# Causal attention with a mixture of experts behind it: the first pass over 66 rows, the products with V in two blocks a group, and the second pass masked in PSUM by TensorE

**Profiler page.** The page is one execution under the profiler, slowest core; times in us unless marked ns, Lnnn a source line. Parts: engine busy times, 40 slices in busy tenths (PEclk is TensorE's granted clock), DMA queues, the critical chain, the costliest instruction groups (busy, mean ns, idle before and its releaser), DMA issues. The chain is left out here.

```text
span 584.4 us, 10810 instructions
## 1 busy us (share of the span) xinstructions
PE 457.5 (78%) x3583; PEld 270.5 (46%) x3587; DVE 279.7 (48%) x630; ACT 220.2 (38%) x368; POOL 253.1 (43%) x303
## 2 busy tenths in 40 slices
PE   3998999999999999997568340399989989999300
PEld 1652223333333333332457330278878878878200
DVE  2637445555555555551598866133323323333195
ACT  3540444445555555457233230022222222223235
POOL 2000234444444444445147776445555545553150
PEclk9995558888888888888985555599999999999755
DMA  8797024342324343222425420122222222221344
GB/s 294 246 297 218 1 73 110 74 109 73 108 73 127 86 123 89 85 73 74 144 74 109 107 74 0 47 65 82 74 64 80 72 72 72 73 72 56 135 179 144
DMA packets 47460, 60.33 MB, mean 103 GB/s; under 512 B 5876, under 2 KB 36996, under 8 KB 47428
## 3 DMA queue, kind: packets, MB, share of 16 engines
q1 hardware_dynamic: 41860, 47.52, 27.8%
q0 software_dynamic: 5568, 12.37, 7.0%
HBM read 40.80 MB, written 18.90 MB: 102 GB/s over the span
## 5 line engine op out<-in xcount | busy, mean ns | idle before, releaser
L705 DVE TENSOR_REDUCE m<-ps 128x1 f32<-128x512 f32 (+3 forms) x176 | 107.8, 638 | 86.2 <-PE ps L982 84.2
L578 ACT ACTIVATE w<-ps 128x1024 f32<-128x1024 f32 (+1 forms) x96 | 84.8, 885 | 109.7 <-PE ps L1000 109.7
L457 POOL TENSOR_SCALAR_AFFINE_SELECT w<-w 128x256 f32<-128x256 f32 (+1 forms) x96 | 46.3, 482 | 173.5 <-ACT w L578 172.5
L1134 PE MATMUL ps<-hold_q,w 128*128 128x128 bf16 x1128 | 91.6, 225 | 0.0
L1134 PEld LDWEIGHTS ps<-hold_q,w 128*128 x1128 | 76.5, 99 | 10.9 <-issue 0.7
L880 DVE TENSOR_TENSOR wqkv<-wqkv 128x512 bf16<-128x512 f32 x47 | 32.6, 694 | 93.2 <-ACT wqkv L628 93.2
L507 POOL DMA_INDIRECT hold_v<-x_scr,gidx x47 | 45.1, 960 | 61.9 <-PE ps L1122 57.0
L979 PE MATMUL ps<-w,hold_q 64*128 64x512 bf16 (+3 forms) x256 | 71.0, 330 | 1.2 <-ACT hold_v L549 1.0
L1147 PE MATMUL ps<-w,wqkv 128*128 x564 | 69.5, 272 | 0.1
L628 ACT ACTIVATE wqkv<-ps 128x512 f32<-128x512 f32 x47 | 28.1, 598 | 106.8 <-PE ps L1134 106.8
L1014 PE MATMUL ps<-w,hold_v 128*32 128x128 f32 (+3 forms) x512 | 62.2, 564 | 1.2 <-POOL w L457 1.2
(11 more groups left out here) (140 smaller groups left out, 462.1 us busy)
## 6 DMA issues: line engine op xcount, KB each, us to landing
hold_w<-W_dram SPq DMA_DIRECT2D x32, 512.0 KB, 5.0
q_scr<-w SPq DMA_DIRECT2D x16, 256.0 KB, 3.0
k_scr<-w SPq DMA_DIRECT2D x16, 256.0 KB, 3.2
hold_q<-q_scr SPq DMA_DIRECT2D x16, 256.0 KB, 3.8
w<-k_scr SPq DMA_DIRECT2D x16, 256.0 KB, 4.6
w<-y_scr SPq DMA_DIRECT2D x4, 1024.0 KB, 9.1
ax<-xT_dram SPq DMA_DIRECT2D x4, 512.0 KB, 7.7
x_scr<-hold_q SPq DMA_DIRECT2D x4, 512.0 KB, 5.0
```

The lines of the kernel that those rows point to most:

```text
L457: pool.affine_select(v, v, [[0, len(heads)], [1, P]], ALU.is_ge, 0.0, base=0, channel_multiplier=-1).then_inc(sel_done, 1)
L578: act.activation(dst, src, ACT.Exp, scale=1.0 / HD ** 0.5).then_inc(exp_done, 1)
L705: dve.tensor_reduce(m8[:, g % 2, heads[0]:heads[-1] + 1, i], bank, X, ALU.max).then_inc(bank_free, 1)
L1134: ins = pe.matmul(ps[:, 2 + k, f * P:(f + 1) * P], w1[:, bass.ds(e, 1), o:o + P].rearrange("p o n -> p (o n)"), xgT[:, k, (r * KC + c) * P ...
```

**Old kernel.**

- median of 3 runs: 585.77 us (581.41 to 585.84)
- profiled execution, its own time: 586.43 us
- its span in the profile: 584.4 us
- PE busy: 457.5 us, 78%
- PE weight loads busy: 270.5 us, 46%
- VectorE (DVE) busy: 279.7 us, 48%
- ScalarE (ACT) busy: 220.2 us, 38%
- GpSimd (POOL) busy: 253.1 us, 43%
- mean granted TensorE clock: 0.829 of full speed
- attention, 100 to 250 us: PE busy: 23.5 to 24.3 of every 25 us, granted clock 0.86 to 0.91
- products with V (PE) x512: 62.2 us
- second pass (PE) x256: 57.7 us
- first pass (PE) x256: 71.0 us
- masks of the first pass (PE) x176: 47.4 us
- GpSimd's selections x96: 46.3 us

**Computes.**

```python
B, S, H = hidden_states.shape            # 4, 512, 256
num_heads = 16; head_dim = H // num_heads    # 16
qkv = jnp.einsum('bsh,oh->bso', hidden_states, w_qkv)
...
scores = jnp.einsum('bhqd,bhkd->bhqk', q, k) * scale
causal = jnp.tril(jnp.ones((S, S), dtype=bool))
scores = jnp.where(causal, scores, jnp.finfo(scores.dtype).min)
probs = jax.nn.softmax(scores, axis=-1)
attn = jnp.einsum('bhqk,bhkd->bhqd', probs, v)
attn = jnp.transpose(attn, (0, 2, 1, 3)).reshape(B, S, H)
return jnp.einsum('bsh,oh->bso', attn, w_o)
...
x = _layernorm(x + _L0_attn_ref(x, w_qkv, w_o), axis=-1)
x = _layernorm(x + _L0_ffn_ref(x, router_w, W1, W2), axis=-1)   # 16 experts, top 2
```

**Change tried.** The first pass runs over 66 rows in place of 64: the two added rows hold zeros on the query side and ones on the key side, so the maxima's rows move from 64 and 65 to 66 and 67, and the second pass runs over 68. The zeros are put there by one more DMA, and the first pass now waits for it. In the second pass TensorE adds the mask to the diagonal parts in PSUM by a product of its own, and GpSimd's selections are gone. The exponentials go to six buffers, one for each unit of a group, in place of a ring of four. The products with V come in two blocks: key tiles 0 and 1 after the last step, 2 and 3 after the second step of the next group.

```diff
--- before.py
+++ after.py
@@ -30,6 +30,7 @@
 HALF = 8
 TURNS = B * NH // HALF
 ROWS = 4 * HD
+MROW = ROWS + 2
 GH = 4
 GROUPS = B * NH // GH
 STACKS = 4
@@ -37,7 +38,6 @@
 VT = 32
 FIRSTS = 2 * GH + GH // 2 + 1
 UNITS = 6
-PRING = 4
 SRING = 2
 BRING = 3
 XRING = 4
@@ -137,7 +137,9 @@
 
         late = w2[:, E // 2:, :].rearrange("p e c -> p (e c)")
         xTs = late[:, 0:8192].rearrange("p (a c n) -> p a c n", a=2, c=KC)
-        pf = late[:, 0:8192].bitcast(F32).rearrange("p (r n) -> p r n", r=PRING)
+        pf = [late[:, 2048 * n:2048 * (n + 1)].bitcast(F32) for n in range(4)]
+        hw = wqkv[:, :, :, :].rearrange("p a c n -> p (a c n)")
+        pf += [hw[:, 0:2048].bitcast(F32), hw[:, 2048:3072].bitcast(F32)]
         wstg = late[:, 8192:8192 + 4096].bitcast(F32)
         wqkv_f = wstg[:, 0:1536].rearrange("p (c n) -> p c n", c=KC)
         wo_f = wstg[:, 1536:2048].rearrange("p (c n) -> p c n", c=KC)
@@ -160,7 +162,6 @@
         xg = hold_v[:, 0:1024].bitcast(BF16).rearrange("p (r n) -> p r n", r=XRING)
         xgT = hold_q[:, 512:1024].bitcast(BF16).rearrange("p (r n) -> p r n", r=2)
         ysb = hold_q[:, 1024:1536].rearrange("p (r n) -> p r n", r=2)
-        hw = wqkv[:, :, :, :].rearrange("p a c n -> p (a c n)")
         hf = hw[:, 0:2048].bitcast(F32).rearrange("p (r n) -> p r n", r=2)
         hhi = hw[:, 0:2048].rearrange("p (r n two) -> p r n two", r=2, two=2)[:, :, :, 1]
         hlo = hw[:, 2048:3072].rearrange("p (r n) -> p r n", r=2)
@@ -235,11 +236,11 @@
         w_hi, w_lo, x_hi, x_lo = sem("w_hi"), sem("w_lo"), sem("x_hi"), sem("x_lo")
         qkv_rdy, qkv_hi, qkv_lo, v_cp = sem("qkv_rdy"), sem("qkv_hi"), sem("qkv_lo"), sem("v_cp")
         ev_out = [sem(f"ev_out{m}") for m in range(4)]
-        ones_in = sem("ones_in")
+        ones_in = [sem("ones_in0"), sem("ones_in1")]
         stk_in = [sem(f"stk_in{k}") for k in range(STACKS)]
         mrow_in = [sem(f"mrow_in{k}") for k in range(STACKS)]
         bank_rdy, bank_free, m_hi = sem("bank_rdy"), sem("bank_free"), sem("m_hi")
-        s2_rdy, exp_done, sel_done, pv_done = sem("s2_rdy"), sem("exp_done"), sem("sel_done"), sem("pv_done")
+        s2_rdy, exp_done, pv_done = sem("s2_rdy"), sem("exp_done"), sem("pv_done")
         o_cp, nrm_step = sem("o_cp"), sem("nrm_step")
         wch_in = [sem(f"wch_in{n}") for n in range(W_SLOTS)]
         wch_hi, wch_lo, late_lo = sem("wch_hi"), sem("wch_lo"), sem("late_lo")
@@ -340,12 +341,12 @@
 
                 sp.wait_ge(bank_free, TURN["m", g] + 1)
                 for part in range(2):
-                    sp.dma_start(qstk[ROWS + part:ROWS + part + 1, g % STACKS, :, :].rearrange("o h (i q) -> o (h i) q", i=QT),
+                    sp.dma_start(qstk[MROW + part:MROW + part + 1, g % STACKS, :, :].rearrange("o h (i q) -> o (h i) q", i=QT),
                                  mrow[:, g % 2, part, :]).then_inc(mrow_in[g % STACKS], 16)
 
             def load_ones(s):
-                sp.dma_start(kstk[ROWS:ROWS + 2, s:s + 2, :, :].rearrange("o s h (i q) -> o (s h i) q", i=QT),
-                             onesb[0:2, :].unsqueeze(1).to_broadcast([2, 2 * GH * QT, P])).then_inc(ones_in, 16)
+                sp.dma_start(kstk[ROWS:MROW + 2, s:s + 2, :, :].rearrange("o s h (i q) -> o (s h i) q", i=QT),
+                             onesb[0:4, :].unsqueeze(1).to_broadcast([4, 2 * GH * QT, P])).then_inc(ones_in[s // 2], 16)
 
 
             for m in range(4):
@@ -355,6 +356,8 @@
             load_stack(1)
             sp.wait_ge(cst, 17)
             load_ones(0)
+            sp.dma_start(qstk[ROWS:MROW, :, :, :].rearrange("o s h (i q) -> o (s h i) q", i=QT),
+                         maskb[0:2, P:2 * P].unsqueeze(1).to_broadcast([2, STACKS * GH * QT, P])).then_inc(ones_in[0], 16)
             store_qk(B - 1)
             for m in range(4):
                 sp.wait_ge(ev_out[m], B * 32)
@@ -437,7 +440,7 @@
             made(pool.memset(ones_f[:, :], 1.0))
             made(pool.memset(maskb[:, :], 0.0))
 
-            made(pool.affine_select(maskb[:, :], maskb[:, :], [[0, 2], [-1, P]], ALU.is_ge, NEG, base=0, channel_multiplier=1))
+            made(pool.affine_select(maskb[:, 0:P], maskb[:, 0:P], [[-1, P]], ALU.is_ge, NEG, base=0, channel_multiplier=1))
 
             made(pool.affine_select(before[:, :], onesb[:, :], [[1, P]], ALU.is_gt, 0.0, base=0, channel_multiplier=-1))
             made(pool.iota(e_i[:, :], [[1, E]], base=0, channel_multiplier=0))
@@ -449,14 +452,6 @@
             made(pool.memset(v32[:, :, :, :, HD:VC].rearrange("p b k h c -> p (b k h) c"), 1.0))
             made(pool.memset(hold_v[:, B * QT * NH * VC:], 0.0))
 
-            def causal(g, n):
-
-                _, heads, stride = SECOND[n]
-                pool.wait_ge(exp_done, UNITS * g + n + 1)
-                v = pf[:, (UNITS * g + n) % PRING, 0:stride * len(heads)].rearrange("p (h q) -> p h q", q=stride)[:, :, 0:P]
-                pool.affine_select(v, v, [[0, len(heads)], [1, P]], ALU.is_ge, 0.0, base=0,
-                                   channel_multiplier=-1).then_inc(sel_done, 1)
-
             def half_low(n):
                 stage, high, low = half_views(n)
                 pool.wait_ge(wch_hi, n + 1)
@@ -464,7 +459,6 @@
 
             for g in range(GROUPS):
                 for n in range(UNITS):
-                    causal(g, n)
                     if n % 2 == 1:
                         half_low(PER_GROUP * g + n // 2)
 
@@ -569,12 +563,11 @@
                 s = UNITS * g + n
                 kt, heads, stride = SECOND[n]
                 act.wait_ge(s2_rdy, s + 1)
-                if s >= PRING:
-                    g0, n0 = (s - PRING) // UNITS, (s - PRING) % UNITS
-                    act.wait_ge(pv_done, QT * g0 + SECOND[n0][0] + 1)
+                if g > 0:
+                    act.wait_ge(pv_done, QT * (g - 1) + kt + 1)
                 src = ps[:, S2B + 2 * (s % SRING):S2B + 2 * (s % SRING) + 2, :].rearrange("p b n -> p (b n)")
                 src = src[:, 0:stride * len(heads)].rearrange("p (h q) -> p h q", q=stride)[:, :, 0:S - P * kt]
-                dst = pf[:, s % PRING, 0:stride * len(heads)].rearrange("p (h q) -> p h q", q=stride)[:, :, 0:S - P * kt]
+                dst = pf[n][:, 0:stride * len(heads)].rearrange("p (h q) -> p h q", q=stride)[:, :, 0:S - P * kt]
                 act.activation(dst, src, ACT.Exp, scale=1.0 / HD ** 0.5).then_inc(exp_done, 1)
 
             def half_high(n):
@@ -976,7 +969,7 @@
                 i, heads = FIRST[n]
                 w = (i + 1) * P
                 for c, h in enumerate(heads):
-                    pe.matmul(bank[:, c * w:(c + 1) * w], qstk[0:ROWS, g % STACKS, h, i * P:w], kstk[0:ROWS, g % STACKS, h, 0:w],
+                    pe.matmul(bank[:, c * w:(c + 1) * w], qstk[0:MROW, g % STACKS, h, i * P:w], kstk[0:MROW, g % STACKS, h, 0:w],
                               start=(c == 0), stop=False, skip_group_check=True)
                 diagonal = bank[:, 0:w * len(heads)].rearrange("p (h n) -> p h n", n=w)[:, :, i * P:w]
                 pe.matmul(diagonal, identb[:, :], maskb[:, 0:P].unsqueeze(1).to_broadcast([P, len(heads), P]),
@@ -996,14 +989,19 @@
                     pe.wait_ge(exp_done, s - SRING + 1)
                 kt, heads, stride = SECOND[n]
                 banks = ps[:, S2B + 2 * (s % SRING):S2B + 2 * (s % SRING) + 2, :].rearrange("p b n -> p (b n)")
+                per = S // stride
                 for c, h in enumerate(heads):
-                    ins = pe.matmul(banks[:, c * stride:c * stride + S - kt * P],
-                                    kstk[0:ROWS + 2, g % STACKS, h, kt * P:(kt + 1) * P],
-                                    qstk[0:ROWS + 2, g % STACKS, h, kt * P:S], start=True, stop=True)
+                    pe.matmul(banks[:, c * stride:c * stride + S - kt * P],
+                              kstk[0:MROW + 2, g % STACKS, h, kt * P:(kt + 1) * P],
+                              qstk[0:MROW + 2, g % STACKS, h, kt * P:S], start=(c % per == 0), stop=False, skip_group_check=True)
+                for c in range(0, len(heads), per):
+                    diagonal = banks[:, c * stride:(c + per) * stride].rearrange("p (h n) -> p h n", n=stride)[:, :, 0:P]
+                    ins = pe.matmul(diagonal, maskb[:, 0:P], identb[:, :].unsqueeze(1).to_broadcast([P, per, P]),
+                                    start=False, stop=True, skip_group_check=True)
                 ins.then_inc(s2_rdy, 1)
 
             def times_v(g, kt):
-                pe.wait_ge(sel_done, UNITS * g + THROUGH[kt])
+                pe.wait_ge(exp_done, UNITS * g + THROUGH[kt])
                 if kt == 0 and g > 0:
                     pe.wait_ge(o_cp, g)
                 for n, (t, heads, stride) in enumerate(SECOND):
@@ -1012,7 +1010,7 @@
                     for c, h in enumerate(heads):
                         v = (g // (NH // GH) * QT + kt) * NH + g % (NH // GH) * GH + h
```

(16 more changed lines are left out.)

**Forecast.** TensorE was taken to bound the attention stage: 1.6 us saved, 0.9 added and 0.1 from fewer V blocks gave 0.8 us a group, 12 to 13 over sixteen, less about 1 at the start: 574 us, range 566 to 583.

**Outcome.** The kernel now needs 3.8% less time.

The changed kernel takes 561.69 us (median of 4 runs, 561.41 to 563.63) where the kernel before took 585.81 us beside it: the ratio is 0.9619, 95% interval 0.9561 to 0.9678, 24.1 us or 3.8% less. The prediction had the direction and just under half of the size (574 us, and no less than 566). Executions of one kernel differ by how long TensorE's clock was down in them, and the ratios leave out those more than 1.5% above the fastest.

A forecast was written before the change was run, and what follows sets the result against it.

The forecast's parts named there:

- What a passage costs: TensorE in the attention stage: each change between 64 rows and more costs about 0.09 us; 26 fewer make 2.3 us a group.
- What the pause takes back: Before the outputs are turned back: the pause's end stays fixed, so eight passages ahead of it (0.7 us) only lengthen it.
- The masks: Second pass on TensorE: eleven mask products a group add 1.04 us, of which 0.12 us hides in the pause.
- The blocks of V: Products with V: two blocks in place of four save 0.1 us a group, beside the passages they end.
- The work in sum: Attention stage: 1.6 us saved, 0.9 added, 0.1 from fewer V blocks; 0.8 us a group, 12 to 13 over sixteen.
- the clock as a constant: Behind each group's pause: the pause stays and with it the stretch at 1.2 GHz; no gain was counted for it.
- The forecast's way to the slower side: Bunched V blocks bring a second pause and clock fall each group: 27 us, about 600 us; chance of slower 0.06.
- The start: Start of the stage, paced by VectorE's maxima: it waits for one more transfer and gives about 1 us back.

**Why the prediction was right in direction and half of the size.**

**The main cause.** TensorE has less to do in each of the sixteen groups, and less of the stage runs at 1.2 GHz. A group without a fall of the clock takes 11.03 us in place of some 12.0, and 47 us of the stage are at 1.2 GHz in place of 76; each makes about half of the 28.2 us by which the stage became shorter (2.0 us of that went to its later start and 1.6 us to what follows it). Both hang on the first pass over 66 rows, which ends the passages between 64-row products and those over more rows. That is shown: the changed kernel with only the first pass put back over 64 rows takes 665.98 us in place of 561.69. The passages cost 1.45 us a group in time (12.48 against 11.03 us at 2.4 GHz), and they hold TensorE's clock down: 264 us of that run's stage were at 1.2 GHz, against 47 in the changed kernel. The rows do not carry the gain by themselves: 66 rows alone, in the kernel before, took 589.0 us against 591.3, with long stretches at 1.2 GHz. With six exponential buffers and TensorE's masks beside the rows (V still in four blocks) it was 562.8 us, with six buffers and two blocks of V (GpSimd's selections kept) 558.8 us. Which of these parts keeps the clock from staying down is open.

**What a passage costs: right.** The prediction read 0.09 us for each passage from start-to-start times and counted 26 fewer a group. Eight lie ahead of the pause; the other 18, 14 at the rows and four at the blocks of V, were to save 1.6 us. The rows alone shortened a group at 2.4 GHz from 12.0 (derived from groups with one fall) to 10.74 us, 1.3 us, which is what those 14 come to. The Trainium skill, "TensorEngine Tiling (Array Packing)", section "Key Properties", says that a change of tiling mode drains TensorE. The trace agrees, if a 64-row product counts as another mode than one over 66: a 128-column mask was followed after 0.16 us by a 64-row product and after 0.07 by a 66-row one.

**What the pause takes back: right.** The prediction held that the pause before the outputs are turned back ends at a fixed time after an exponential of ScalarE's, so that the eight passages ahead of it only lengthen it. From the start of that exponential to the turning back it was 3.11 us before (152.79 to 155.90) and 3.10 us after (151.75 to 154.85). The pause grew from 0.73 to 1.03 us, and ahead of the last unit before it TensorE now waits another 0.3 us for VectorE to free a bank (0.37 us from the start of a mask to the next start, where a mask without a wait takes 0.06).

**The masks: too dear.** They were put at 0.9 us a group outside the pause. With V in two blocks they cost 0.6 us (10.42 us a group with GpSimd's selections back, 11.03 with the masks), with V in four blocks 0.8 us (10.74 and 11.52). Where the rest of their 1.04 us hid was not traced. The run without them was nevertheless only 3 us faster than the changed kernel, since it had 65 us at 1.2 GHz in place of 47.

**The blocks of V: right in work.** The four passages (0.36 us) and 0.1 us more make 0.46 us a group. Four blocks in the changed kernel made a group 0.49 us longer (11.52 us); in the kernel before, two blocks with six buffers made it 0.3 us shorter. In the whole time they brought nothing here: 562.8 us with four, 561.7 with two.

**The work in sum: about right.** 1.0 us a group (12.0 to 11.03) where 0.8 was forecast: 1.3 from the rows and 0.3 from blocks and buffers, less 0.6 for the masks. With the pause filled in both kernels, so that the clock hardly fell, their stages differed by some 16 us once the time at 1.2 GHz was taken out; the forecast was 12 to 13.

**The step that failed: the clock as a constant.** The prediction held that the pause stays, "and with it the stretch at 1.2 GHz behind it", so its sum had no term for a change of the clock. The pause stayed, 1.03 us in place of 0.73. The stretches did not: before, 13 groups in a row had one of 3.4 us, and the first slow stretch reached 31.8 us into the stage; after, that one reached 16.1 us in, and five of the first twelve groups had no fall. Time at 1.2 GHz in the stage went from 76 to 47 us, which at up to half of itself is some 13 to 14.5 us, about half of the stage's gain of 28.2 us. It is the term that the forecast lacked by 12 us. A little over half of it comes from the first slow stretch (15.7 of 29 us), for which the prediction had nothing either.

What the prediction did not ask is what else beside the pause the clock goes by. With the first pass over 64 rows the changed kernel stayed at 1.2 GHz for 242 us in which TensorE counted as busy throughout. A product of zeros over 64 rows and 16 columns in each unit, with the scores left at 66 rows, made three of four executions 614.7 to 625.6 us, and the fourth 573.4; the same product over 128 rows left all four at 563.6 to 571.4. The pause matters as well: a fall stood by each pause of 0.73 us, and with four unused products in the pause both kernels got faster, from 561.7 to 544.9 us and from 586.1 to 571.1. The Trainium skill, "TensorE: Matmul & The Clock Gate", section "A second HAM failure mode: psum-queue depth-cycling", tells of a kernel whose clock went up and down because TensorE idled for moments between groups of matmuls. The falls by the pauses agree with it; the 242 us at 1.2 GHz, with no idle time in them, do not.

**The forecast's way to the slower side** was a second pause with a second fall of the clock in each group. It did not come. That the direction came out is in part luck: the sum left the clock out, and the clock alone can turn the sign, as the same kernel with the first pass over 64 rows took 666 us.

**The start: too small.** About 1 us was allowed for the wait for the added transfer. TensorE waited 3.5 us for it, and the second pass began 2.0 us later than before.

**Left open.** No run tells why a given order of products keeps the clock up. Long stretches at 1.2 GHz mostly ended within a few microseconds behind a block of products with V, which looked like a cause; with V in four blocks the changed kernel had less time at 1.2 GHz, not more. The six exponential buffers were not run apart from the masks or the blocks.

**What to carry to other kernels.**

Add up TensorE's work from start-to-start times at one clock, and treat the time at 1.2 GHz as a term of its own, with its own range: here edits worth 0.3 to 1.5 us of work a group moved it by 12 to 217 us. Products over 64 rows in between products over more cost about 0.09 us at each passage here, even with nothing to wait for; two rows of zeros that bring both to one shape cost the products themselves nothing that the trace shows (0.28 us for 640 columns), and once the wait for their transfer (3.5 us). When a trace shows falls of the clock at a short pause, test it with unused products in that pause before trusting any sum.

**What the runs showed of the hardware that I had not expected.**

- TensorE can be busy by the profile for 241.33 of 242.00 us and be granted 1.2 GHz for all but the first 2.4 of them (first pass over 64 rows, masks over 128). A busy TensorE in the profile is no sign that its clock is up.
- Added work made kernels faster: four unused 512-column products a group in the pause took 17 us off the changed kernel and 15 us off the kernel before.
- Less work was worth little or nothing where the clock answered: 66 rows alone saved 1.3 us a group at 2.4 GHz and 0.7% of the time (interval 0.1 to 1.3%), and two blocks of V with six buffers saved 0.3 us a group, while the time went up by 0.6% (interval 0 to 1.2%).
- The clock can settle into a pattern: in the kernel before eleven groups in a row took 13.65 to 13.8 us with one fall in each; the changed kernel with its first pass over 64 rows took 20.5 us a group, ten in a row, all at 1.2 GHz.
